# A recurrence in steps of four times, with the overflow network's first layer in three float32r passes over 256 columns

**Trace summary.** The page is one execution under the profiler, slowest core; times in us unless marked ns, Lnnn a source line. Parts: engine busy times, 40 slices in busy tenths (PEclk is TensorE's granted clock), DMA queues, the critical chain, the costliest instruction groups (busy, mean ns, idle before and its releaser), DMA issues. The chain is left out here.

```text
span 1414.7 us, 43893 instructions
## 1 busy us (share of the span) xinstructions
PE 1277.8 (90%) x17602; PEld 1179.7 (83%) x17602; DVE 746.8 (53%) x1589; ACT 467.9 (33%) x966; POOL 306.4 (22%) x556
## 2 busy tenths in 40 slices
PE   6699999999999999853999999889999998979886
PEld 4599999999999999743777777789999997978886
DVE  3655555555555555442566666234444443557774
ACT  2233333333333333312344444211221222145452
POOL 0011111111111111111222222060000002745453
PEclk9899999999999999966999999899999999989998
DMA  7111111111111110025654543570000001345430
GB/s 250 41 33 34 32 32 32 32 32 32 32 32 32 32 32 25 27 56 106 155 129 100 130 105 84 111 184 11 15 13 13 15 12 49 119 117 175 151 110 28
DMA packets 95389, 97.24 MB, mean 69 GB/s; under 512 B 21506, under 2 KB 88836, under 8 KB 95136
## 3 DMA queue, kind: packets, MB, share of 16 engines
q1 hardware_dynamic: 90624, 86.79, 23.6%
q0 software_dynamic: 3584, 8.99, 2.0%
q10 hardware_dynamic: 1120, 0.59, 0.2%
HBM read 63.88 MB, written 32.79 MB: 68 GB/s over the span
## 5 line engine op out<-in xcount | busy, mean ns | idle before, releaser
L836 POOL TENSOR_TENSOR pkey<-prob,sm 128x256 f32<-128x256 f32 x128 | 74.6, 614 | 453.2 <-DVE sm L659 453.2
L1495 PE MATMUL pm<-h,ow 128*128 128x128 f32 x832 | 98.6, 277 | 0.0
L1495 PEld LDWEIGHTS pm<-h,ow 128*128 128x128 f32 x832 | 95.0, 192 | 0.0
L1600 DVE TENSOR_SCALAR ohid<-pm,ob 128x128 f32<-128x128 f32 x208 | 58.3, 344 | 41.7 <-PE pm L1495 41.4
L1572 ACT ACTIVATE h<-ph,rb 128x64 f32<-128x64 f32 x128 | 34.5, 314 | 127.4 <-PE ph L1482 127.2
L1353 ACT COPY mprobT<-mps 128x512 f32<-128x512 f32 x64 | 37.5, 585 | 116.4 <-PE mps L1196 116.3
L645 DVE TENSOR_REDUCE mx<-score 128x8 f32<-128x528 f32 x64 | 44.7, 699 | 56.2 <-PE score L477 56.2
L1138 POOL TENSOR_TENSOR rq<-q_pad,rq_one 16x40 f32<-16x40 f32 x128 | 32.0, 250 | 185.6 <-PE mps L1179 158.4
L1482 PE MATMUL ph<-h,wh 128*128 128x64 f32 x512 | 66.5, 274 | 0.4 <-ACT h L1572 0.4
L1514 PE MATMUL py<-w_hi,hid_lo 128*128 128x256 f32 x208 | 61.9, 298 | 4.9 <-DVE hid_lo L1613 4.9
L1482 PEld LDWEIGHTS ph<-h,wh 128*128 128x128 f32 x512 | 64.1, 197 | 0.6 <-ACT h L1572 0.6
(11 more groups left out here) (326 smaller groups left out, 4157.1 us busy)
## 6 DMA issues: line engine op xcount, KB each, us to landing
fk<-in_L_ffn_w SPq DMA_DIRECT2D x16, 1024.0 KB
v_half<-fv_d SPq DMA_DIRECT2D x32, 272.0 KB, 4.2
fv_d<-x1T SPq DMA_DIRECT2D x16, 272.0 KB
xrow<-in_x SPq DMA_DIRECT2D x16, 256.0 KB, 2.7
fq_d<-x1T SPq DMA_DIRECT2D x32, 128.0 KB
fk_d<-x1T SPq DMA_DIRECT2D x32, 128.0 KB
mxrow<-in_x SPq DMA_DIRECT2D x16, 256.0 KB, 4.4
x_d<-x SPq DMA_DIRECT2D x32, 128.0 KB, 3.2
```

The source lines that it names most:

```text
L836: m = pool.tensor_tensor(pkey[:, SPB * half:SPB * half + SPB, q], prob[u][:, half, q, :, 1 - q:1 - q + L], bc(sm[u][:, half, q], [P, SPB, ...
L1495: m = pe.matmul(pm[half][:, n * P:(n + 1) * P], ow1[:, k, f * P:(f + 1) * P], h[u][:, k], start=(k == 0), stop=(k == KT - 1))
L1600: dve.tensor_scalar(hid[:, f], pm[half][:, n * P:(n + 1) * P], ob1[:, f:f + 1], 0.0, ALU.add, ALU.max).then_inc(mlp["hid_done"], 1)
```

**Starting point.**

- median of 3 runs: 1420.05 us (1418.36 to 1432.81)
- profiled execution: 1416.53 us
- span of its profile: 1414.7 us
- TensorE busy: 1277.8 us (90%)
- weight loads of TensorE busy: 1179.7 us (83%)
- VectorE busy: 746.8 us (53%)
- ScalarE busy: 467.9 us (33%)
- GpSimd busy: 306.4 us (22%)
- granted TensorE clock, mean: 0.955

**Computes.**

```python
# recurrence: h0 = cond, then 64 steps, one after the other
xW = jnp.einsum('ntd,dh->nth', x, Wx) + b
next_h = jnp.tanh(prev_h @ Wh + xw)
...
# mixture: 4096 tokens, 8 experts, at most 320 tokens each
probs = jax.nn.softmax(xf @ router_w + router_b, axis=-1)
eid = jnp.argmax(probs, axis=-1)
rank = (jnp.cumsum(onehot, axis=0)[jnp.arange(N), eid] - 1.0).astype(jnp.int32)
valid = rank < C                                  # C = 320
h = jax.nn.relu(jnp.einsum('ecd,edh->ech', buf, w1) + b1[:, None, :])
y = jnp.einsum('ech,ehd->ecd', h, w2) + b2[:, None, :]
y_tok = y[eid, pos] * vmask
yov = jax.nn.relu(xf @ ow1 + ob1) @ ow2 + ob2     # overflow network: 256 -> 1024 -> 256
out = y_tok + yov * (1.0 - vmask)
x = x + out
```

**Patch.** The stage works on quads: four times, 256 columns, in 16 iterations, 13 of them with the overflow network. The input products take all 256 columns. The first layer runs over the quad in three passes: `ow1` is split once, at the start of the stage, into high and low parts (GpSimd and VectorE), and the state of each quad into `h_hi` (ScalarE) and `h_lo` (VectorE). The 16 products of a quad's first layer (8 blocks of features, 2 of the depth) are three float32r matmuls each; half of them stand after the first recurrent step, half after the second. Rows, logits and second layer keep their 128 columns, one half of the quad after the third step and one after the fourth. The casts and differences of the hidden values go in two halves of 4 feature blocks of 256 columns. `h`, `hid` and `ow2` take room that other arrays have later, so the load of expert 1 moves from this stage to the start of the experts' stage, and the parts of the experts' first weights lend theirs to `ow1`. In the diff, the first `quad` is TensorE's, the second ScalarE's, the third VectorE's; the last line is at the start of the experts' stage.

```diff
-        for e in range(2):
-            load_expert(nc, sp, t, e, ew1[e], ew2[e], eb1[e], e_loaded[e])
+        load_expert(nc, sp, t, 0, ew1[0], ew2[0], eb1[0], e_loaded[0])
...
+        pool.wait_ge(start_loaded, 96)
+        pool.tensor_copy(ow1_hi[:], ow1[:]).then_inc(S["ow1_hi_done"], 1)
...
-                    pe.matmul(ph[u][m][:, 0:P], wx[:, k, m * P:(m + 1) * P],
-                              x1T[:, k, bass.ds(j * 2, 2)].rearrange("p t b -> p (t b)"),
+                    pe.matmul(ph[u][m][:, 0:4 * B], wx[:, k, m * P:(m + 1) * P],
+                              x1T[:, k, bass.ds(n * 4, 4)].rearrange("p t b -> p (t b)"),
...
-            pe.wait_ge(S["h_done"], j * 4 + 4)
-            pe.wait_ge(mlp["hid_done"], j * 8)
-            for half in range(2):
-                for n in range(4):
-                    for k in range(KT):
-                        f = 4 * half + n
-                        m = pe.matmul(pm[half][:, n * P:(n + 1) * P], ow1[:, k, f * P:(f + 1) * P], h[u][:, k],
-                                      start=(k == 0), stop=(k == KT - 1))
-                m.then_inc(mlp["hid_ps"], 1)
+            pe.wait_ge(S["split_lo"], n + 1)
+            for i in (2 * half, 2 * half + 1):
+                if not isinstance(n, int) or n * 16 + 4 * i > 4:
+                    pe.wait_ge(mlp["hid_done"], n * 16 + (4 * i - 4))
+                for m in range(2):
+                    f = 2 * i + m
+                    out, cols = pm[i % 2][:, m * 2 * P:(m + 1) * 2 * P], slice(f * P, (f + 1) * P)
                     for k in range(KT):
+                        pe.matmul(out, ow1_lo[:, k, cols], h_hi[:, k], start=(k == 0), stop=False)
+                        pe.matmul(out, ow1_hi[:, k, cols], h_lo[:, k], start=False, stop=False)
+                        ins = pe.matmul(out, ow1_hi[:, k, cols], h_hi[:, k], start=False, stop=(k == KT - 1))
+                ins.then_inc(mlp["hid_ps"], 1)
...
+        def quad(n, u, up=True, down=True):
+
+            inputs(n, u)
+            for i in range(4):
+                step(n, u, i)
+                if i < 2 and up:
+                    mlp_up(n - 1, i)
+                if i >= 2:
+                    rows_and_logits(n - 1, 1 - u, i - 2)
+                    if down:
+                        mlp_down(n - 2, i - 2)
...
+        def state_high(n, u):
+
+            act.wait_ge(S["h_done"], n * 8 + 8)
+            if not isinstance(n, int) or n > 0:
+                act.wait_ge(mlp["hid_ps"], n * 4)
+            act.copy(h_hi[:], h[u]).then_inc(S["split_hi"], 1)
+
+        def quad(n, u, wide=True, narrow=True):
+
+            if wide:
+                split(n - 2)
+            for i in range(4):
+                tanh(n, u, i)
+            if narrow:
+                state_high(n, u)
...
+        def state_low(n, u):
+            dve.wait_ge(S["split_hi"], n + 1)
+            dve.tensor_tensor(h_lo[:], h[u], h_hi[:].bitcast(F32), ALU.subtract).then_inc(S["split_lo"], 1)
...
+        def quad(n, u, up=True, down=True):
+            if down:
+                low(n - 2)
+            if up:
+                hidden(n - 1)
+            for i in range(2):
+                rows(n - 1, i)
+                if down:
+                    out(n - 2, i)
+            if up is not None and (not isinstance(n, int) or n < QMAIN):
+                state_low(n, u)
...
+        load_expert(nc, sp, t, 1, ew1[1], ew2[1], eb1[1], e_loaded[1])
```

More of the change, by code:

```diff
@@ L178, in build @@
             hid_parts = [sbuf(l1, f"hid_{n}", [P, FT, CAP], F32R) for n in ("hi", "lo")]
+            w1_parts = [sbuf(l1, f"ew1_{n}", [P, KT, HID], F32R) for n in ("hi", "lo")]
             mlp = {n: sem(l1, "o_" + n) for n in "hid_ps hid_done hi_done lo_done y_ps y_done stored".split()}
@@ L181, in build @@
                 recurrence(nc, c, sbuf, sem, t, const, ident, cond, wx, wh, b, ow1, rw, start_loaded, x1T, h_rows, logits, x1_d, fv,
-                           ob1, w2_parts, hid_parts, mlp, ew1, ew2, eb1, e_loaded)
+                           ob1, w1_parts, w2_parts, hid_parts, mlp, ew1, ew2, eb1, e_loaded, fk)
             with ExitStack() as c:
                 experts(nc, c, sbuf, sem, t, const, ident, h_rows, logits, x1_d, xtab_d, fv, x1T,
-                        ob1, ow1, w2_parts, hid_parts, mlp,
+                        ob1, ow1, w1_parts, w2_parts, hid_parts, mlp,
                         ew1, ew2, eb1, e_loaded)
@@ L1399, in by_parity, with recurrence @@
     return ap.rearrange("b (j r) d -> b j r d", r=2)[:, bass.ds(j, n), par]
-def recurrence(nc, c, sbuf, sem, t, const, ident, cond, wx, wh, b, ow1, rw, start_loaded, x1T, h_rows, logits, x1_d, x1_rows, ob1, w2_parts, hid_parts, mlp,
-               ew1, ew2, eb1, e_loaded):
-    ow2 = sbuf(c, "ow2", [P, FT, D])
+def recurrence(nc, c, sbuf, sem, t, const, ident, cond, wx, wh, b, ow1, rw, start_loaded, x1T, h_rows, logits, x1_d, x1_rows, ob1, w1_parts, w2_parts, hid_parts, mlp,
+               ew1, ew2, eb1, e_loaded, ew_room):
+    ow2 = cut(h_rows.rearrange("p j d -> p (j d)"), STEPS2 * (D + 1) - FT * D, (FT, D))
+    ew_room = ew_room[:].rearrange("p k n -> p (k n)")
     rbias, ob2 = sbuf(c, "rbias", [P, E]), sbuf(c, "ob2", [P, D])
-    h = [sbuf(c, f"h{u}", [P, KT, 2 * B]) for u in range(2)]
-    hid = sbuf(c, "ohid", [P, FT, P])
-    hid_hi, hid_lo = (part[:, :, 0:P] for part in hid_parts)
+    h = [cut(ew_room, 4096 + 2048 + u * KT * 4 * B, (KT, 4 * B)) for u in range(2)]
+    h_hi, h_lo = (sbuf(c, n, [P, KT, 4 * B], F32R) for n in ("h_hi", "h_lo"))
+    hid = cut(ew_room, 4096, (FT, 2 * P))
+    hid_hi, hid_lo = (part[:, :, 0:2 * P] for part in hid_parts)
+    ow1_hi, ow1_lo = w1_parts
+    QUADS, QMAIN = STEPS2 // 2, MAIN // 2
     ow2_hi, ow2_lo = w2_parts
@@ L1419, in recurrence @@
     pr = c.enter_context(nc.psum_tensor("prow", [P, 512], F32))
-    names = ("rest_loaded base_done condT_ps h0_done h_ps h_done kept ow2_hi_done ow2_lo_done row_ps row_done logit_done")
+    names = ("rest_loaded base_done condT_ps h0_done h_ps h_done kept ow2_hi_done ow1_hi_done ow1_lo_done ow2_lo_done split_hi split_lo row_ps row_done logit_done")
     S = {n: sem(c, "r_" + n) for n in names.split()}
@@ L1429, in _ @@
             (rbias[:], t["L1_ffn_router_b"].partition_broadcast(P)), (ob2[:], t["L1_ffn_ob2"].partition_broadcast(P)),
-            (ow2[:], t["L1_ffn_ow2"].rearrange("(k p) n -> p k n", p=P)),
+            (ow2, t["L1_ffn_ow2"].rearrange("(k p) n -> p k n", p=P)),
             (ob1[:], t["L1_ffn_ob1"].rearrange("(m p) -> p m", p=P)),
@@ L1457, in _, with inputs, step @@
                 pool.tensor_tensor(row, row, ob2[:], ALU.add).then_inc(S["base_done"], 1)
[L1459 to L1463, removed]
+        for n in range(QMAIN, QUADS):
+            pool.wait_ge(S["h_done"], n * 8 + 8)
+            pool.tensor_copy(x1T[:, :, n * 4:n * 4 + 4], h[n % 2].rearrange("p k (t b) -> p k t b", b=B)).then_inc(S["kept"], 1)
     @block.tensor
     def _(pe):
-        def inputs(j, u):
+        def inputs(n, u):
             for m in range(KT):
                 for k in range(KT):
-                    pe.matmul(ph[u][m][:, 0:P], wx[:, k, m * P:(m + 1) * P],
-                              x1T[:, k, bass.ds(j * 2, 2)].rearrange("p t b -> p (t b)"),
+                    pe.matmul(ph[u][m][:, 0:4 * B], wx[:, k, m * P:(m + 1) * P],
+                              x1T[:, k, bass.ds(n * 4, 4)].rearrange("p t b -> p (t b)"),
                               start=(k == 0), stop=(k == KT - 1), skip_group_check=True)
-        def step(j, u, par, first=False):
-            src, o = (h[1 - u], B) if par == 0 else (h[u], 0)
+        def step(n, u, i, first=False):
+            src, o = (h[1 - u], 3 * B) if i == 0 else (h[u], (i - 1) * B)
             if first:
@@ L1478, in step @@
             else:
-                pe.wait_ge(S["h_done"], j * 4 + 2 * par)
+                pe.wait_ge(S["h_done"], n * 8 + 2 * i)
             for k in range(KT):
                 for m in range(KT):
-                    ins = pe.matmul(ph[u][m][:, par * B:(par + 1) * B], wh[:, k, m * P:(m + 1) * P], src[:, k, o:o + B],
+                    ins = pe.matmul(ph[u][m][:, i * B:(i + 1) * B], wh[:, k, m * P:(m + 1) * P], src[:, k, o:o + B],
                                     start=False, stop=True, skip_group_check=True)
@@ L1485, in step @@
                         ins.then_inc(S["h_ps"], 1)
-        def mlp_up(j, u):
-            pe.wait_ge(S["h_done"], j * 4 + 4)
-            pe.wait_ge(mlp["hid_done"], j * 8)
-            for half in range(2):
-                for n in range(4):
-                    for k in range(KT):
-                        f = 4 * half + n
-                        m = pe.matmul(pm[half][:, n * P:(n + 1) * P], ow1[:, k, f * P:(f + 1) * P], h[u][:, k],
-                                      start=(k == 0), stop=(k == KT - 1))
-                m.then_inc(mlp["hid_ps"], 1)
@@ L1499, in rows_and_logits, with mlp_up @@
[L1499 to L1502, removed]
+        def mlp_up(n, half):
```

(139 more changed lines are left out.)

**After the run.** About level: a run takes 0.45% less time than it did.

| | before | after |
|---|---|---|
| median | 1423.88 us (20 runs) | 1417.34 us (20 runs, 1402.10 to 1422.45) |
| span of the profile | 1414.7 us | 1416.9 us |
| length of the recurrence stage in the profile | 286.8 us | 281.7 us |

The ratio of the times is 0.9955, with a 95% interval of 0.9938 to 0.9973: 6.5 us faster, not 20. The profile of before is of an execution at the fast end of its runs, so the two spans don't show the gain. Code ahead of the stage is the same in both kernels, yet the stage began at 901.5 us in one profile and at 906.5 in the other (901.5 to 911.0 over all profiles of this study). So stages are compared by their length here, from the first transposes of `cond` on TensorE to the first memset of the next stage on VectorE.

A forecast was written before the change was run, and what follows sets the result against it. The prediction took TensorE to bound the kernel where the change acts. It summed 17 us from the steady cycle plus 6 from the moved load minus 3 of losses to about -20 us: 1400 us, range 1391 to 1410.

The forecast's parts named there:

- The steady cycle: Recurrence stage, steady part: a quad takes about 18.1 us for 19.5; twelve full quads save about 17 us, less up to 5.
- the deduction of up to 5 us: Input products of 256 columns: eight take 1.8 to 2.3 us per quad for 1.76, cutting the 17 us by up to 5.
- The moved load: One expert's load moved behind the stage: VectorE's 11.4 us wait for an output store goes, worth about 6 us.
- I put them off the path: New casts and differences on ACT and VectorE, 512 columns, fall in the 2.6 us opening of a quad, so cost nothing.
- 3 us of losses: Two more recurrent steps at the stage's start with nothing under them, and slower input products: 3 us lost.
- The way to the other side: Output store, or chain of cast, difference, first layer, adds 3 us per quad: about 1436 us; slower by over 1%: 0.04.

**Why the prediction was right on its gains and wrong on its sum.**

The forecast was 20 us less, as 17 from a shorter steady cycle, 6 from a moved load, and 3 lost at the start and in the input products. The kernel became 6.5 us faster (1423.88 to 1417.34 us, ratio 0.9955, 0.9938 to 0.9973). The main cause of the missing gain is one VectorE subtraction that waited 9 us for a run of GpSimd's additions and held up TensorE.

- **The steady cycle: right.** A quad (four times of the recurrence) was forecast at 18.1 us for 19.5, since TensorE never idles there and the float32r matmuls of 256 columns that take the place of the fp32 ones start every 0.12 us. It is 17.89 us. Over twelve quads that is 19 us; the input products of 256 columns were no slower than twice those of 128, so the deduction of up to 5 us for them wasn't needed.
- **The moved load: right.** Starting one expert's load later was to end an 11.4 us wait for a store, worth 6 us. With that move alone in the kernel before, the stage became 5.8 us shorter (286.8 to 281.0 us) and the kernel 4.8 us faster (1416.4 us beside 1421.2).
- **"I put them off the path": this is the step that failed.** The new subtraction that makes the low part of the state was counted as 512 columns on VectorE that fit in the 2.6 us opening of a quad. In twelve of thirteen quads it does, at 0.68 us. In the third it took 9.64 us, because GpSimd was in the middle of 32 back-to-back additions of 0.73 us to the residual rows, and the subtraction ended 0.54 us after the last of them. The first layer now needs that result (before, it read the state itself), so TensorE stood 7.6 us and ran at a lower clock after that: the quad took 27.3 us instead of 17.9. With the same additions let through at most one per recurrent step, and nothing else changed, the subtraction takes 0.78 us, the quad 17.99 us, and the kernel 1408.4 us (ratio to before 0.9902); the unchanged kernel, measured once more in another comparison, took 1417.8 (0.9983). With the run of additions started 14 us later, the long wait moved along with it, to a quad in which the loads were over (DMA share 0.05), and ended again 0.55 us after the run.
- **3 us of losses: undersized.** They stood for two recurrent steps at the start with nothing under them and for slower input products. The stage got 5.1 us shorter (286.8 to 281.7). With 19 us from the cycle and 6 from the load gained, and 9.4 lost in the third quad, 10.5 us remain for start and end. The end was left out of the sum, and the last four times took 15.4 us instead of 9.0. The last quad has four recurrent steps in a row with nothing under them but short rows; TensorE idles 0.4 us after the first and after the second, and its granted clock was 0.66 in that quad. In profiles where it was 0.98 the same quad took 11.6 us. With matmuls put in the gaps the clock was 1.00 and the stage 4.0 us shorter than without; since the clock also stayed up without them, it isn't shown that the gaps bring it down. At the start the first quad's granted clock was 0.62, so it ran mostly at 1.2 GHz, and its fourth step waited 4.4 us; moving a cast out of its chain gained only 1.55 us in the first two quads.
- **The way to the other side was nearly named.** It was said that the chain of the state's cast, the difference and the first layer, or the store of the single output buffer, might add 3 us in every quad. The chain added 9.4 us in one, for a reason that the prediction did not have. The store never made VectorE wait.

The Trainium skill has a rule on this, page "SBUF — State Buffer", section "Who interferes with whom": VectorE and GpSimd share a pair of SBUF ports, and a VectorE instruction with both inputs in SBUF contends with a GpSimd instruction that reads SBUF, the first one having the ports for its whole instruction. The trace agrees on which instructions hold each other: the subtraction reads the state and its high part in SBUF, the additions read SBUF, and VectorE's instructions that read PSUM kept their pace beside the same additions (0.88 us for two). It does not agree on how long: a hold of one instruction would be about 0.7 us here, an estimate from the 0.73 us of an addition, and the wait went on over 13 additions. The measurement decides.

**What to carry to other kernels.**

When a change puts a new VectorE instruction with two SBUF inputs on TensorE's path, look in the timeline for what GpSimd does at that time. A long unbroken run of GpSimd work can hold it to the run's end, here for 9 us, even if that run belongs to something uncritical; spread the run out. And before multiplying a steady saving by the number of cycles, walk through the first and last cycles, with their idle gaps and the granted clock that the profile shows there.

**What the runs showed of the hardware that was not expected.**

- A VectorE subtraction of 128x512 (0.68 us) waited 9 us over 13 GpSimd additions in two profiles of one kernel (9.64 and 9.63 us), and 6.8 us in a third kernel; each time it finished 0.54 to 0.55 us after GpSimd's last addition. Other subtractions, of hidden values (128x1024, 1.22 us), were held only up to 0.6 us by the same run of additions, in the kernel before too (1.80 and 1.34 us). Size alone does not decide: in one of the profiles with a 9 us wait, the same 128x512 subtraction, started 0.56 us into the same run, took 0.71 us, and GpSimd's addition took 1.18 us instead of 0.72. The three long waits began directly behind another VectorE instruction, but so did one subtraction of hidden values that was held only 0.5 us. What makes the difference is open.
- The last quad, with the same instructions, took 15.1 to 15.4 us in three profiles at a granted clock of 0.66 or 0.67, and 11.64 us in two at 0.98. Both kinds of profile have the same idle gaps of TensorE there, about 0.4 us after the first and second step. What decides the clock is open.
